# RMS norm and the q and k projections done in two parts by tokens, with skip terms moved to ScalarE and the last du to GpSimd

### Which function is being tuned?

```python
h  = gru(x, cond)                                   # 32 steps in sequence
delta = softplus(h @ W_delta @ W_dt + b_dt)
state = scan(exp(delta * A), delta * B(h) * h)      # per step, 256 x 16 states
x2 = x + (state . C(h) + h * D)                     # "skip terms": h * D, and x
xn = x2 * rsqrt(mean(x2 * x2, -1) + 1e-6) * g_norm * (1 + scale) + shift
q, k, v = split(xn @ W_qkv)                         # then RMS norm of q and k per head
o = softmax(q k^T / 4) v
z = o + o @ W_out
out = x2 + w2(layer_norm(gelu(silu(w1(z)))))        # ternary weights, 8 bit activations
```

### Which lines change?

Steps 0 to 22 (`EARLY` = 23, the end of chunk FOURTH) and steps 23 to 31 now go through the norm separately. ScalarE squares the early part once chunk FOURTH is reduced, TensorE sums it, GpSimd multiplies it by the modulation and by rstd, and TensorE adds its q and k products. The late part then goes the way of before, with VectorE's multiplications and all eight q and k matmuls over its columns. v stays whole. ScalarE makes the skip slices of the last three chunks; GpSimd makes du of the last chunk. ScalarE loads the table of logarithm and exponential ahead of the last two decays, and its weight sums 4 and 5 change places with the new work. The transposes of x2T for the residual come behind the late q and k matmuls; three dummy matmuls behind them are gone, and one of the three after the last readout. (The semaphore `res_ready` is replaced by `late_ready`, which counts 2 + 1 + 1.)

```diff
@@ -245,7 +245,7 @@
         xm_ready, xn_ready = sem("xm_ready"), sem("xn_ready")
         raw_psum, usq_ready, ums_psum, uln_ready = sem("raw_psum"), sem("usq_ready"), sem("ums_psum"), sem("uln_ready")
         urs_ready, qk_ready, v_psum2, v_ready = sem("urs_ready"), sem("qk_ready"), sem("v_psum2"), sem("v_ready")
-        rt_psum, res_ready = sem("rt_psum"), sem("res_ready")
+        rt_psum, late_ready = sem("rt_psum"), sem("late_ready")
         s_psum, mx_ready, sub_ready, exp_ready = sem("s_psum"), sem("mx_ready"), sem("sub_ready"), sem("exp_ready")
         den_ready, inv_ready, p_ready, pT_ready = sem("den_ready"), sem("inv_ready"), sem("p_ready"), sem("pT_ready")
         pv_psum, oT_ready, zo_psum = sem("pv_psum"), sem("oT_ready"), sem("zo_psum")
@@ -364,10 +364,19 @@
         def ternary_weight(w):
             return (w1i[:].rearrange("p q c -> p (q c)"), w2i[:].rearrange("p q c -> p (q c)"))[w]
 
+        def tokens(tile, part):
+            return tile.rearrange("p (b t) -> p b t", b=BL)[:, :, PARTS_OF_X[part]]
+
+        def square_sums(part):
+            n = BL * (PARTS_OF_X[part].stop - PARTS_OF_X[part].start)
+            return banks[:, 6, part * P:part * P + n]
+
         def all_b(tile):
             return tile.rearrange("p (b t) -> p b t", b=BL)
 
         FILL_FROM, SCAN_END_0 = 2, 10
+        EARLY = CHUNKS[FOURTH][1]
+        PARTS_OF_X = (slice(0, EARLY), slice(EARLY, T))
 
         STEP_WEIGHT = 2
         INPUT_GATES = {0: 1, 1: 2, 5: 3}
@@ -649,6 +658,17 @@
                     else:
                         pe.matmul(banks[:, V_BANK, 0:D], shift[:, q], w_qkv[:, q, 2 * D:3 * D], start=(q == 0), stop=False,
                                   skip_group_check=True)
+
+            def square_sum(part):
+
+                pe.wait_ge(sq_ready, part + 1)
+                for q in range(Q):
+                    mm = pe.matmul(square_sums(part), mean_ones[:], tokens(sq[:, q], part), start=(q == 0), stop=(q == Q - 1), skip_group_check=True)
+                mm.then_inc(ssq_psum, 1)
+
+            def norm_part(part, q):
+                for u in range(2 * Q):
+                    pe.matmul(tokens(qk_columns(u), part), qk_weight(q, u), tokens(xn[:, q], part), start=False, stop=False, skip_group_check=True)
 
             def keep_clock(bank, count):
 
@@ -699,30 +719,28 @@
             keep_clock(SPARE_5, 3)
             for u in (2, 3):
                 shift_part(u)
+            square_sum(0)
             pe.wait_ge(scan_ready[LAST], nth(LAST, Q, Q))
             keep_clock(SPARE_5, 3)
             pe.wait_ge(read_ready[LAST], nth(LAST, Q, Q))
-            keep_clock(SPARE_5, 3)
-
-            pe.wait_ge(sq_ready, 1)
-            for q in range(Q):
-                mm = pe.matmul(banks[:, 6, 0:TOK], mean_ones[:], sq[:, q], start=(q == 0), stop=(q == Q - 1))
-            mm.then_inc(ssq_psum, 1)
+            keep_clock(SPARE_5, 2)
+            pe.wait_ge(xn_ready, 1)
+            norm_part(0, 0)
+            square_sum(1)
+            pe.wait_ge(xn_ready, 2)
+            norm_part(0, 1)
+            pe.wait_ge(late_ready, Q + 1)
+            for u in range(2 * Q):
+                for q in range(Q):
+                    mm = pe.matmul(tokens(qk_columns(u), 1), qk_weight(q, u), tokens(xn[:, q], 1), start=False, stop=(q == Q - 1),
+                                   skip_group_check=True)
+                if u % 2 == 1:
+                    mm.then_inc(raw_psum, 1)
 
             pe.wait_ge(vT_ready[LAST], nth(LAST, 1, 1))
             for q in range(Q):
                 mm = pe.transpose(banks[:, 7, q * P:(q + 1) * P], x2T[:, q].rearrange("p b t -> p (b t)"), ident[:, 0:P])
             mm.then_inc(rt_psum, 1)
-            keep_clock(R_BANK, 3)
-
-            for u in range(2 * Q):
-                if u == 0:
-                    pe.wait_ge(xn_ready, 1)
-                for q in range(Q):
-                    mm = pe.matmul(qk_columns(u), qk_weight(q, u), xn[:, q], start=False, stop=(q == Q - 1),
-                                   skip_group_check=True)
-                if u % 2 == 1:
-                    mm.then_inc(raw_psum, 1)
             pe.wait_ge(loaded_o, ALL_O)
             for u in range(2):
                 pe.wait_ge(usq_ready, u + 1)
@@ -738,7 +756,7 @@
             for half in range(Q):
 
                 if half == 0:
-                    pe.wait_ge(res_ready, 1)
+                    pe.wait_ge(late_ready, Q + 2)
                     pe.wait_ge(urs_ready, 2)
                 else:
                     pe.wait_ge(v_ready, 2)
@@ -889,6 +907,29 @@
                 act.wait_ge(halfm_ready, 4)
                 act.activation(ternary_weight(w)[:, at], w_raw[:, w, at], ACT.Sign, bias=minus_magic[:]).then_inc(wq_done, 1)
 
+            def skip_slices(k):
+
+                t0, t1 = CHUNKS[k]
+                act.wait_ge(x2_ready, k - 1)
+                act.wait_ge(h_ready, t1)
+                for q in range(Q):
+                    term = act.activation(slices(k)[:, N, q], hidden_all(k)[:, q], ACT.Identity, scale=cols[:, D_SKIP + q:D_SKIP + q + 1])
+                term.then_inc(skip_ready[k], 1)
+                act.activation(slices(k)[:, N + 1], xT[:, :, t0:t1].rearrange("p q t b -> p q b t"), ACT.Copy).then_inc(skip_ready[k], 1)
+
+            def norm_squares(part):
+
+                act.wait_ge(x2_ready, (FOURTH + 1, len(CHUNKS))[part])
+                at = PARTS_OF_X[part]
+                act.activation(sq[:].rearrange("p q (b t) -> p q b t", b=BL)[:, :, :, at], x2T[:, :, :, at], ACT.Square).then_inc(sq_ready, 1)
+
+            def norm_rstd(part):
+
+                act.wait_ge(ssq_psum, part + 1)
+                act.activation(tokens(rstd[:], part), square_sums(part).rearrange("p (b t) -> p b t", b=BL), ACT.Ln, bias=EPS_Q).then_inc(ln_ready, 1)
+                act.wait_ge(ln_ready, part + 1)
+                act.activation(tokens(rstd[:], part), tokens(rstd[:], part), ACT.Exp, scale=-0.5).then_inc(rstd_ready, 1)
+
             def set_step_bias():
 
                 act.activation(banks[:, STEP_BANK, 0:Q * 32 + 2 * N], step_bias[:], ACT.Copy).then_inc(stepbias_ready, 1)
@@ -918,21 +959,21 @@
                 if s == SHIFT_ACT:
                     shift_modulation()
 
+            skip_slices(THIRD)
             parts_of_step(LAST)
             scale_modulation()
             sign(3)
+            act.preload_act_table_set("natural_log_exp_and_others")
             decays(SECOND)
             decays(LAST)
-            act.preload_act_table_set("natural_log_exp_and_others")
-            for i in (4, 5):
-                weight_sum(i)
-
-            act.wait_ge(x2_ready, len(CHUNKS))
-            act.activation(sq[:], x2T[:].rearrange("p q b t -> p q (b t)"), ACT.Square).then_inc(sq_ready, 1)
-            act.wait_ge(ssq_psum, 1)
-            act.activation(rstd[:], banks[:, 6, 0:TOK], ACT.Ln, bias=EPS_Q).then_inc(ln_ready, 1)
-            act.wait_ge(ln_ready, 1)
-            act.activation(rstd[:], rstd[:], ACT.Exp, scale=-0.5).then_inc(rstd_ready, 1)
+            norm_squares(0)
+            skip_slices(SECOND)
+            weight_sum(4)
+            norm_rstd(0)
+            skip_slices(LAST)
+            weight_sum(5)
+            norm_squares(1)
+            norm_rstd(1)
             weight_sum(6)
 
             for u in range(2):
@@ -1142,7 +1183,6 @@
             rates(dve, SECOND)
             softplus(LAST)
             rates(dve, LAST)
-            inputs(dve, LAST)
             sum_states(FOURTH)
             dve.wait_ge(last_spread, 1)
             for q in range(Q):
@@ -1157,14 +1197,16 @@
 
             dve.wait_ge(mod_ready, 2 * Q)
             dve.wait_ge(x2_ready, len(CHUNKS))
+            late = PARTS_OF_X[1]
             for q in range(Q):
-                dve.tensor_tensor(all_b(xn[:, q]), x2T[:, q], mod[:, q].unsqueeze(2).broadcast_to([P, BL, T]), ALU.mult).then_inc(xm_ready, 1)
-            dve.wait_ge(rstd_ready, 1)
-            dve.wait_ge(xm_ready, Q)
-            dve.tensor_tensor(xn[:], xn[:], rstd[:].unsqueeze(1).broadcast_to([P, Q, TOK]), ALU.mult).then_inc(xn_ready, 1)
+                dve.tensor_tensor(tokens(xn[:, q], 1), x2T[:, q, :, late], mod[:, q].unsqueeze(2).broadcast_to([P, BL, T - EARLY]), ALU.mult).then_inc(late_ready, 1)
+            dve.wait_ge(rstd_ready, 2)
+            dve.wait_ge(late_ready, Q)
+            xn_late = xn[:].rearrange("p q (b t) -> p q b t", b=BL)[:, :, :, late]
+            dve.tensor_tensor(xn_late, xn_late, tokens(rstd[:], 1).unsqueeze(1).broadcast_to([P, Q, BL, T - EARLY]), ALU.mult).then_inc(late_ready, 1)
             dve.wait_ge(rt_psum, 1)
             dve.wait_ge(loaded_o, ALL_O)
-            dve.tensor_tensor(res[:], banks[:, 7, 0:D], b2_all[:], ALU.add).then_inc(res_ready, 1)
+            dve.tensor_tensor(res[:], banks[:, 7, 0:D], b2_all[:], ALU.add).then_inc(late_ready, 1)
             dve.wait_ge(small_ready, 4)
             for half in range(Q):
```

(23 more changed lines are left out.)

### What did one profiled run look like?

The page is one execution under the profiler, slowest core; times in us unless marked ns, Lnnn a source line. Parts: engine busy times, 40 slices in busy tenths (PEclk is TensorE's granted clock), DMA queues, the critical chain, the costliest instruction groups (busy, mean ns, idle before and its releaser), DMA issues.

```text
span 129.9 us, 6450 instructions; the slowest of 8 cores (127.6 to 129.9 us)
## 1 busy us (share of the span) xinstructions
PE 105.6 (81%) x2665; PEld 71.1 (55%) x2665; DVE 90.0 (69%) x290; ACT 67.5 (52%) x271; POOL 63.5 (49%) x124
## 2 busy tenths in 40 slices
PE   6907999899898989898889897829995979659671
PEld 6903665656676766666667565616653845413130
DVE  1021445647688788888988897989985097679981
ACT  3000246356575765665636768666724566239740
POOL 6000020004557759579699899699883007311120
PEclk9975699999999999999999999985599999999999
DMA  3792610215132242231321401105887830000001
GB/s 68 116 276 98 106 26 32 47 32 122 46 87 84 52 130 58 67 100 50 103 71 43 149 24 44 47 10 154 152 229 141 209 129 5 0 8 0 0 0 40
DMA packets 10338, 10.25 MB, mean 79 GB/s; under 512 B 2754, under 2 KB 9410, under 8 KB 10308
## 3 DMA queue, kind: packets, MB, share of 16 engines
q1 hardware_dynamic: 10308, 9.83, 29.7%
HBM read 9.63 MB, written 0.19 MB: 76 GB/s over the span
## 4 chain that ended last, share of the span: by engine, by line
DVE 37%; PE 23%; issue 11%; POOL 10%; ACT 9%; DMA 6%; SPq 1%; DVEq 1%; POOLq 0%
PE banks L582 7%; DMA w_ih<-in_w_ih 6%; DVE state L1071 5%; DVE units L1014 4%; DVE n_pre L1007 4%; DVE rn L1004 4%; PE banks L540 4%; ACT n_tanh L823 3%; PE banks L531 3%; DVE soft L1057 3%; DVE x2T L1089 2%; POOL fed L415 2%; POOL read L432 2%; POOL rate L399 2%; PE banks L656 2%
## 5 line engine op out<-in xcount | busy, mean ns | idle before, releaser
L582 PE MATMUL banks<-w_hh,units 128*4 128x64 f32 x1536 | 28.2, 222 | 6.3 <-DVE units L1021 5.7
L582 PEld LDWEIGHTS banks<-w_hh,units 128*4 128x4 f32 x1536 | 22.1, 88 | 13.7 <-DVE units L1021 12.3
L815 ACT ACTIVATE r_tanh<-banks 128x64 f32<-128x64 f32 x32 | 7.2, 224 | 29.3 <-PE banks L582 29.1
L547 PE MATMUL banks<-gi,ident 128*128 128x64 f32 (+1 forms) x108 | 19.1, 295 | 0.2 <-ACT r_tanh L815 0.2
L656 PE MATMUL banks<-w1i,ident_b 128*128 128x512 bf16 x62 | 16.2, 395 | 3.0 <-DVE h_pre L1260 1.2
L432 POOL TENSOR_TENSOR read<-state,bc_all 128x256 f32<-128x256 f32 (+1 forms) x16 | 13.2, 826 | 8.7 <-DVE state L1071 8.5
L547 PEld LDWEIGHTS banks<-gi,ident 128*128 128x128 f32 x108 | 14.7, 189 | 4.2 <-issue 0.4
L399 POOL TENSOR_TENSOR rate<-soft,a_pos 128x512 f32<-128x512 f32 (+1 forms) x7 | 8.9, 1278 | 14.0 <-DVE soft L1057 14.0
L415 POOL TENSOR_TENSOR fed<-du,bc_all 128x256 f32<-128x256 f32 (+1 forms) x16 | 12.8, 826 | 0.2 <-POOL du L408 0.2
L1004 DVE SCALAR_TENSOR_TENSOR rn<-r_tanh,banks 128x64 f32<-128x64 f32 x32 | 6.9, 216 | 8.4 <-ACT r_tanh L815 5.8
L1014 DVE STREAM_TRANSPOSE units<-n_tanh 128x64 f32<-128x64 f32 x32 | 9.4, 295 | 4.6 <-ACT n_tanh L823 1.3
(11 more groups left out here) (171 smaller groups left out, 185.4 us busy)
## 6 DMA issues: line engine op xcount, KB each, us to landing
w_raw<-in_w SPq DMA_DIRECT2D x16, 128.0 KB, 4.1
bc_all<-bc_rows SPq DMA_DIRECT2D x12, 128.0 KB
w_ih<-in_w_ih SPq DMA_DIRECT2D x1, 768.0 KB, 7.4
w_hh<-in_w_hh SPq DMA_DIRECT2D x3, 256.0 KB, 7.7
w_qkv<-in_w_qkv SPq DMA_DIRECT2D x6, 128.0 KB, 3.3
w_emb<-in_w_emb SPq DMA_DIRECT2D x4, 128.0 KB, 3.3
b_all<-in_b SPq DMA_DIRECT2D x1, 512.0 KB, 7.5
ln_g_all<-in_ln_g SPq DMA_DIRECT2D x1, 512.0 KB, 7.0
```

The source lines that it names most:

```text
L547: return pe.matmul(banks[:, bank, 0:c1 - c0], ident[:, t0:t0 + P], gi[:, s // GROUP, c0:c1], start=True, stop=False, skip_group_check=True)
L582: mm = pe.matmul(banks[32 * j:32 * j + BL, bank, 0:GATE], h_of(s, q), w_hh[:, gate, q, j], start=False, stop=(q == Q - 1), skip_group_chec ...
```

### How long did it take before?

| what | value |
|---|---|
| time, median of 3 runs | 131.78 us (131.57 to 132.19) |
| time of the profiled execution | 132.04 us |
| its span, slowest core (core 7) | 129.9 us |
| spans of the 8 cores | 127.6 to 129.9 us |
| mean granted clock of core 7 | 0.947 |
| granted clock in 88 to 91, 91 to 94, 94 to 104 us | 0.50, 0.57, 1.00 |
| busy: PE, DVE, ACT, POOL | 81%, 69%, 52%, 49% |
| last step's hidden state written | 85.6 us |
| last reduction of x2T | ends 97.9 us |
| last matmul of raw q and k | ends 102.5 us |

### Did it help?

Change in run time: +0.70%.

The changed kernel takes 132.76 us (median of 20 runs; the kernel before, 131.80 us, 20 runs beside them). The ratio is 1.0070, 95% interval 1.0046 to 1.0093: slower by about 0.9 us, where 0.4 us less was forecast. Any of these kernels now and then runs some per cent longer with the cores of a die at a lower clock; the ratios leave such executions out.

A forecast was written before the change was run, and what follows sets the result against it. No engine full; a serial chain from the last reduction of x2T to raw q and k sets the end. Terms -0.95 + 0.35 + 0.25 + 0.1, about -0.25 us, with 0.1 us slack: 131.4 us, range 130.7 to 132.1.

The forecast's parts named there:

- The late part sent alone through the norm: From the last reduction of x2T to raw q and k: the last nine of 32 steps alone save about 0.95 us.
- squares: Squares of the late part in the norm chain, 0.43 us before: to save 0.15 us.
- square sum: Sum of the late squares, mean over features 0.73 us before: to save 0.1 us.
- logarithm and exponential: Logarithm and exponential in the norm chain, about 0.6 us before: to save 0.15 us.
- multiplication by rstd: Late multiplication by rstd in the norm chain, 0.59 us before: to save 0.35 us.
- The matmul pass as a whole: Late q and k matmuls, 2.05 us before: still load all sixteen weights, so to save only 0.2 us.
- The second half of the early passes: Early q and k matmuls behind the late square sum: to cost about 0.1 us beyond rstd's own time.
- The transposes on the path: Transposes of x2T, now between the late q and k matmuls and the head sums: to cost 0.35 us.
- ScalarE's weight sum ahead of the last squares: Weight sum between the last skip terms and last squares, ending near 98.1 us: to cost 0.25 us.
- The reduction itself: Last reduction of x2T: to move little, as late skip terms take back DVE's 0.1 to 0.2 us gain.
- the way to a slower kernel: Last chunk's skip terms on ScalarE, held behind the early square sum, delay the reduction half a microsecond more: 132.1 us.

### Why was the prediction wrong?

**The main cause.** The change adds 16 matmul records with their weight loads to TensorE's stream. That shifts the ends of its 16 KB code blocks by 32 instructions, and one now falls, by the measured place of the stall, ahead of the last record of the output projection, a part that the change doesn't touch. The 128 records of the product of probabilities and v and seven of the projection use up a block in about 2.4 us; the next one's transfer had begun only 0.6 to 1.2 us into that burst, and TensorE stood still for 0.36 to 1.06 us on all eight cores. Behind it the first feed-forward matmul starts later and meets the lower clock on some of them (it took 1.03 instead of 0.60 us on three cores). The two stages together cost 0.94 us in the mean of one profile and 1.32 in the other. With 16 tiny matmuls placed in an idle stretch after step 31, which move the block's end away, the changed kernel took 131.60 us, beside 133.00 without them and 131.75 for the kernel before, and the stall was gone. It was also gone with sixteen dummies fewer in TensorE's opening, at 131.58 us. The kernel before, with 18 more dummies in its opening, got the same stall (0.67 to 1.28 us) and took 133.81 us.

The Trainium skill, "Runtime: NRT & Kernel Launch", section "Instruction fetch mechanics", says that the sequencer fetches the next 16 KiB block, 256 instructions, over its own DMA queue while it executes the present one, and calls the cost of crossing a block "mostly hidden". The block size agrees with the trace (about 255 instructions in each 16 KB transfer); in most of the steps the crossing leaves no gap, but the burst that uses up a block in 2.4 us has one.

**The step that failed.** The forecast ended its sum at the raw q and k and put everything behind at nothing, with no reason given. That is where it failed: the output projection and the first feed-forward stage behind it took 0.94 us more, or 1.32 in the second profile. Of its terms up to the raw q and k, one was too large, and the others nearly right or too pessimistic:

- The late part sent alone through the norm was to save 0.95 us with its matmuls. From the last reduction to the first squares of q and k, a stage that holds half of the matmul pass, it went from 3.60 to 2.94 us, 0.66 less. From start to start on core 6 of both kernels: squares 0.47 to 0.32 us, square sum 0.75 to 0.68, logarithm and exponential 0.65 to 0.50, multiplication by rstd 0.48 to 0.29, first half of the pass 1.20 to 1.12. All of it is near the forecast but the multiplication, which was to save 0.35 us and saved 0.19. The 0.59 us that it went by were measured on the slowest core, where GpSimd multiplied w_out at the same time; on the other seven cores it took 0.43. The matmul pass as a whole went from 2.05 to 1.86 us for 36 columns instead of 128, as was forecast.
- The second half of the early passes was to cost about 0.1 us. The chain has it on the path, ending 0.17 us behind the multiplication by rstd, but the first late matmul starts 0.06 us behind that multiplication, as in the kernel before (0.05). So it cost little or nothing.
- The transposes on the path were to cost 0.35 us. The stage behind them grew by 0.25.
- ScalarE's weight sum ahead of the last squares was to cost 0.25 us. It cost nothing: it had ended before the last reduction did (97.72 against 97.86 us on core 6).
- The reduction itself was to stay where it was. On six of the eight cores it came 0.1 to 0.2 us sooner after the last hidden state (12.05 to 12.11 us instead of 12.16 to 12.26). On the two whose clock was at half for longest after step 31, ScalarE's skip terms waited behind the early rstd and it came up to 0.5 us later (12.39 and 12.71 us). The forecast had named this as the way to a slower kernel. The mean moved by 0.03 us, so this isn't what made it slower.

Without the stall the sum would have been about 0.55 us: 41.4 us from the last hidden state to the output on six cores of the changed kernel with 16 more opening dummies, against 41.9 to 42.1 before. That is more than the 0.25 to 0.35 that was forecast, mostly because the weight sum cost nothing. In the kernel's own time none of it shows clear of noise: with both openings sixteen dummies shorter, and no stall in either, the changed kernel took 131.58 us and the kernel before 131.70.

**What stays open.** The stall-free changed kernel with the 16 small matmuls is not faster than the kernel before (ratio 1.0002). Its profile shows two things against the gain, and which of them sets the time isn't shown: on two cores the clock fell between 100 and 104 us, which cost 1.35 us there (a third lost 0.6 us waiting for the load of w_out), and the last hidden state came at 84.8 us in the mean, 84.3 in the kernel before. Four profiles of the changed kernel and its shifted forms have that state at 84.7 to 84.9 us, a fifth at 84.0, and three of the kernel before and its shifted forms at 84.0 to 84.3, in steps that the split doesn't touch; how much of the measured 0.9 us lies there is open. The changed kernel with 16 more opening dummies has no stall in the projection and still took 132.79 us; what it loses, it loses before the last hidden state (84.9 us instead of 84.3 in the mean). The stall followed 2.2 us and more after a transfer of about 1 us began, so that the block was still under way is argued; that the stall hangs on the place in the stream is shown. And that the delayed matmul runs at half clock is shown, that the stall brings the clock down isn't: between 110 and 118 us the clock fell on 21 of 24 cores in three profiles with the stall, and on 16 of 32 in four without.

### What carries over to other kernels?

Count a change's instructions as well as its work: a few more matmuls anywhere ahead of a dense burst of small ones move the ends of the code blocks, and the cost appears in lines that nobody touched. In the trace look at gaps whose releaser is "issue", at the same record on all cores, and at the engine's instruction queue in the 3 us before; a handful of tiny matmuls in an idle stretch tells within one run whether the place in the stream is the cause. And judge a small change with the alignment held equal, or its worth (here about -0.55 us from the last hidden state to the output) and the stall (0.9 to 1.3 us) are taken for one thing. A duration read on the slowest core alone can be that core's own: look at the same line on a second core before it goes into a sum.

### What did the runs show of the hardware?

- A block of TensorE's code took 0.9 to 1.4 us on its queue around the projection, but the stalled record started 2.2 to 2.9 us after the transfer began. The burst that used up its block in 2.4 us stalled; in the steps, where a block lasted over 4 us on average, most crossings left no gap.
- The length of the stall differed from core to core at the same instruction: 0.36 to 1.06 us in one execution, 0.67 to 1.28 in the shifted kernel before.
- The clock fell to half in two different situations: after stretches with TensorE idle about half of the time (1.10 and 0.86 us busy of 2.00 each), and on two cores in the middle of full work, between 100 and 104 us. The first isn't a rule: with 1.21 and 0.83 us busy of 2.00 another core kept the full clock.
- The same multiplication on VectorE took 0.58 us while GpSimd multiplied w_out, and 0.43 on cores where it didn't.
